# A graph layer rebuilt around tiles of 128 consecutive edges

### What is the reference?

```python
theta = x[dst] - x[src]
w = sigmoid(relu(theta @ W1 + b1) @ W2 + b2)
agg = segment_sum(w * theta, dst, num_segments=n_nodes)
indeg = segment_sum(ones((n_edges, 1)), dst, num_segments=n_nodes)
out = layernorm(x + agg + indeg * (x @ W4 + b4))
```

### Which lines change?

Tiles are now 128 consecutive edges, one on each partition, and a batch is seven tiles; four batches make a chunk of 3584 edges. All edge numbers are loaded once, in rows, and transposed on TensorE into `src_at`, `dst_at` and `rel`. The first stage also writes the three bf16 parts of every node to device memory (`parts_of`); a batch loads those of 42 nodes, 126 rows in all, so that one matmul a tile gives the own side. The destinations are spread over 126 partitions by a DMA (`dst_rows`), from which ScalarE makes `hot_ne`. The scaling moves from ScalarE to VectorE, one instruction a batch; the logit is a product and a reduction for a whole batch. The table's rows are stored whole, 1 KB each, through a ring in on-chip memory. All loops over chunks are unrolled. A path for graphs that don't fit the windows stays as it was, apart from the test that asks for it.

```diff
-B = 4
-NB = 7
-K = B * NB
+BT = 7
+NB = 4
+K = BT * NB
 CHUNK = K * P
+NEAR = 42
+WK = 3 * NEAR
...
+        def load_ids(sp, raw, ids, done):
+            cut = z.blocks * P * P
+            sp.dma_start(raw[:, 0:z.blocks, :], ids[0:cut].rearrange("(b t p) -> t b p", t=P, p=P)).then_inc(done, 16)
...
+        def turn_ids(pe, n, raw, cast, turned, placed, banks):
...
+                last = nc.tensor.transpose(banks[n % 2][:, i * P:i * P + rows_here],
+                                           raw[0:rows_here, b + i, :].bitcast(FP32), ident[0:rows_here, 0:rows_here])
...
+        def table_store(sp, g):
+            slot, _ = ring(g)
+            sp.wait_ge(q_copied, g + 1)
+            sp.dma_start(in_table(table, g), rows[0:z.tp, slot * GT:(slot + 1) * GT, :]).then_inc(table_out[slot], 16)
+
+        def parts_store(sp, g):
+            s, _ = stages(g)
+            sp.wait_ge(low_ready, g + 1)
+            sp.dma_start(parts_of.rearrange("(p i m) f -> p i m f", i=z.each, m=3)[:, g * GT:(g + 1) * GT, :, :],
+                         stage[0:z.tp, s, :, :, :]).then_inc(parts_out[s], 16)
...
         def table_sync(sp):
+            for g in range(z.groups + 2):
+                if g < z.groups:
+                    table_store(sp, g)
+                if g >= 2:
+                    parts_store(sp, g - 2)
+                    if g - 2 + RING < z.groups:
+                        table_load(sp, g - 2 + RING)
...
         def table_scalar(act):
-            each = z.nodes // COPIES
-            for n in range(COPIES):
-                act.dma_start(table[n * each:(n + 1) * each, F:2 * F], x[n * each:(n + 1) * each, :])\
-                    .then_inc(table_out, 16)
...
+            copy_xT(0)
+            for g in range(z.groups + 1):
+                if g + 1 < z.groups:
+                    copy_xT(g + 1)
+                if g < z.groups:
+                    copy_q(g)
+                    high(g)
+                if g:
+                    mid(g - 1)
...
+        def load_parts(sp, g):
+            buf = g % (2 * NB)
+            row = sp.value_load(near_row[0:1, g:g + 1], min_val=0, max_val=3 * z.last_near)
+            sp.dma_start(parts[0:WK, buf, :], parts_of[bass.ds(row, WK), :]).then_inc(parts_in[buf], 16)
+
+        def load_dst_rows(sp, c):
+            n, lo = edges_of(c), c * CHUNK
+            sp.dma_start(dst_rows[0:WK, c % 2, 0:n],
+                         dst[lo:lo + n].rearrange("(a e) -> a e", a=1).to_broadcast([WK, n]))\
+                .then_inc(rows_of_dst_in[c % 2], 16)
...
         def windows_gpsimd(pool):
...
+            pool.wait_ge(src_placed, len(turns))
+            wait_for_table(pool)
+            pool.sem_inc(pool_gate, 1)
+            for g in range(all_batches):
+                if g >= NB:
+                    pool.wait_ge(scaled, g - NB + 1)
+                    pool.sem_inc(pool_gate, 1)
+                for t in range(tiles_of(g)):
+                    nc.gpsimd.indirect_dma_start(
+                        gath[:, (g % NB) * BT + t, :], None, table,
+                        bass.IndirectOffsetOnAxis(ap=src_at[:, g * BT + t:g * BT + t + 1], axis=0))\
+                        .then_inc(gathered[g % NB], 16)
...
         def windows_tensor(pe):
-            def spread(k, j):
...
+            def own_side(g):
...
+                for t in range(tiles_of(g)):
+                    last = nc.tensor.matmul(ps_z[b][:, t, :], hot_ne[0:WK, b, t * P:(t + 1) * P],
+                                            parts[0:WK, buf, :], start=True, stop=True)
...
         def windows_scalar(act):
...
-            def scale_rows(k, j):
...
+            def distance(g):
...
+                nc.scalar.activation(away[0:WK, b, 0:n], dst_rows[0:WK, q, j * BATCH:j * BATCH + n], ACT.Abs,
+                                     bias=neg_ids[0:WK, g:g + 1]).then_inc(away_ready, 1)
...
         def windows_vector(dve):
...
+            def difference(g):
...
+                v.tensor_tensor(diff[:, b, 0:n, :], ps_z[b][:, 0:n, :], gath[:, lo:lo + n, 0:F],
+                                ALU.subtract).then_inc(z_read, 1)
+
+            def weigh(g):
...
+                v.scalar_tensor_tensor(diff[:, b, 0:n, :], diff[:, b, 0:n, :], 0.0,
+                                       w2_rows[:, :].rearrange("p (a f) -> p a f", a=1).to_broadcast([P, n, F]),
+                                       ALU.max, ALU.mult).then_inc(relu_ready, 1)
+
+            def add_logit(g):
...
+                v.tensor_reduce(logit[:, b, 0:n], diff[:, b, 0:n, :], AX.X, ALU.add).then_inc(logit_ready, 1)
...
+            def scale_rows(g):
+                b, n, lo = g % 2, tiles_of(g), (g % NB) * BT
+                dve.wait_ge(wgt_ready, g + 1)
+                v.tensor_tensor(scaled_x[:, b, 0:n, 0:F], gath[:, lo:lo + n, F:2 * F],
+                                scaled_x[:, b, 0:n, F:F + 1].to_broadcast([P, n, F]), ALU.mult).then_inc(scaled, 1)
...
+            for g in range(all_batches):
+                c, j = divmod(g, NB)
+                difference(g)
+                weigh(g)
+                if j == 0 and c:
+                    take_sums(c - 1)
+                add_logit(g)
+                one_hot_rows(g)
+                scale_rows(g)
```

More of the change, by code:

```diff
@@ L31 @@
 EPS = 1e-5
+ROUND = 12582912.0
+BT = 7
+NB = 4
+K = BT * NB
+CHUNK = K * P
+BATCH = BT * P
+NEAR = 42
+WK = 3 * NEAR
+SW = F + 2
+GT = 4
+RING = 13
+STAGES = 4
+GU = 4
+ZR = 10
 class Sizes:
@@ L40, in __init__ @@
         self.chunks = edges // CHUNK
+        self.batches = self.chunks * NB
         left = edges - self.chunks * CHUNK
-        self.tail_parts = left // B
+        assert 0 < left <= BATCH
+        self.left = left
+        self.full_tiles = edges // P
+        self.last_rows = edges - self.full_tiles * P
+        assert 0 < self.last_rows < P
+        self.tiles = self.full_tiles + 1
+        self.tail_tiles = self.tiles - self.chunks * K
+        self.blocks = self.full_tiles // P
+        self.block_left = self.full_tiles - self.blocks * P
         self.last_base = nodes - P
-        assert left == self.tail_parts * B and 0 < self.tail_parts <= P
-        assert self.chunks % 2 == 1 and self.chunks >= 5
+        self.last_near = nodes - NEAR
         self.gp = max(n for n in range(1, P) if edges % (n * GU) == 0 and nodes % (n * GU) == 0)
@@ L49, in __init__ @@
         self.node_tiles = nodes // self.gp
-        self.groups = [(r, min(B * P, nodes - r)) for r in range(0, nodes, B * P)]
-        self.loads = [(r, min(2 * B * P, nodes - r)) for r in range(0, nodes, 2 * B * P)]
-B = 4
-NB = 7
-K = B * NB
[L58 to L71, removed]
+        self.tp = max(n for n in range(1, P + 1) if nodes % (n * GT) == 0)
+        self.each = nodes // self.tp
+        self.groups = self.each // GT
 class Chain:
@@ L86, in wait @@
 def wait(eng, sem, value):
-    if not (isinstance(value, int) and value <= 0):
+    if value > 0:
         eng.wait_ge(sem, value)
@@ new lines, in build @@
+        raw_dst = sb("raw_dst", [P, z.blocks + 1, P], I32)
+        src_at = sb("src_at", [P, z.tiles], I32)
+        dst_at = sb("dst_at", [P, z.tiles])
+        rel = sb("rel", [P, z.tiles], BF16)
+        first_i = sb("first_i", [P, z.batches + NB], I32)
+        near_i = sb("near_i", [P, z.batches + NB], I32)
+        near_row = sb("near_row", [P, z.batches + NB], I32)
+        near_f = sb("near_f", [P, z.batches + NB])
+        neg_ids = sb("neg_ids", [P, z.batches + NB])
+        base_i = sb("base_i", [P, z.chunks + 1], I32)
@@ new lines, in build @@
+        xT = sb("xT", [P, 2, GT * P])
+        parts = sb("parts", [P, 2 * NB, F], BF16)
+        away = sb("away", [P, 2, BATCH], BF16)
+        hot_ne = sb("hot_ne", [P, 2, BATCH], BF16)
+        hot_en = sb("hot_en", [P, 2, BT, P])
+        diff = sb("diff", [P, 2, BT, F])
+        logit = sb("logit", [P, 2, BT])
+        scaled_x = sb("scaled_x", [P, 2, BT, SW])
+        stage = raw_src[:, :, :].bitcast(BF16).rearrange("p a b -> p (a b)")[:, 0:STAGES * GT * 3 * F]\
+            .rearrange("p (s t m f) -> p s t m f", s=STAGES, t=GT, m=3)
@@ L199, in build @@
         ps_hid = ps("ps_hid", [P, 512])
+        ps_rel = [ps_z[n][:, 0:GT, :].rearrange("p t f -> p (t f)") for n in range(2)]
+        ps_ids = [[ps_sum, ps_win], [ps_log, ps_hid]]
         const_in = sem("const_in")
         iota_done = sem("iota_done")
+        const_chain = sem("const_chain")
         const_done = sem("const_done")
[L205 to L216, removed]
-        rel_ready = sem("rel_ready")
-        parts_ready = sem("parts_ready")
-        rel_spread = sem("rel_spread")
+        src_in = sem("src_in")
+        dst_in = sem("dst_in")
+        firsts_out = sem("firsts_out")
+        first_in = sem("first_in")
+        ids_clear = sem("ids_clear")
+        src_cast = sem("src_cast")
+        dst_cast = sem("dst_cast")
+        src_turned = sem("src_turned")
+        dst_turned = sem("dst_turned")
+        src_placed = sem("src_placed")
```

(237 more changed lines are left out.)

668 lines of the change are left out of this document (273 added, 395 removed).

### What did one profiled run look like?

How to read it: one execution, slowest core, us unless ns; L and a number is a source line. 1 busy time by engine, 2 the same in 40 slices (tenths; PEclk the granted TensorE clock), 3 DMA queues, 4 the chain that set the end, 5 groups by cost and what they waited for, 6 DMA issues and landing times.

```text
span 4247.3 us, 78401 instructions
## 1 busy us (share of the span) xinstructions
PE 2450.9 (58%) x20220; PEld 2238.6 (53%) x20220; DVE 2585.3 (61%) x12167; ACT 2254.2 (53%) x5785; POOL 3130.7 (74%) x3231
## 2 busy tenths in 40 slices
PE   3555555555656555555555556555555565555554
PEld 3455555555555555555555555555555555555554
DVE  1566666666666666666666666666666666666665
ACT  1555555555555555555555555555555555555554
POOL 0777777777777777777777777777777777777775
PEclk9788877777777777887777877778887777778777
DMA  6333333333333333333333333333333333333332
GB/s 181 108 107 108 108 108 108 107 108 108 109 108 107 108 108 108 108 109 108 108 108 108 109 108 108 108 108 108 107 108 108 108 108 108 108 107 107 109 108 83
DMA packets 277964, 463.28 MB, mean 109 GB/s; under 512 B 106688, under 2 KB 174544, under 8 KB 277664
## 3 DMA queue, kind: packets, MB, share of 16 engines
q0 software_dynamic: 154944, 422.61, 34.8%
q1 hardware_dynamic: 110200, 31.73, 3.2%
q10 hardware_dynamic: 12520, 6.40, 0.5%
HBM read 446.49 MB, written 20.40 MB: 110 GB/s over the span
## 4 chain that ended last, share of the span: by engine, by line
POOL 72%; issue 23%; ACTq 1%; POOLq 1%; PE 1%; DVE 0%; DMA 0%; ACT 0%; SPq 0%; DVEq 0%
POOL gath L454 72%; ACTq L397 1%; POOLq L89 1%; PE ps_z L379 1%; POOLq L452 0%; PE ps_rel L387 0%; DMA b_rows<-in_L_gnn_b 0%; DMA gath<-table,src_i 0%; POOLq L269 0%; PE ps_sum L495 0%; SPq L423 0%; DVE diff L675 0%; POOLq L447 0%; DVE diff L667 0%; POOLq L448 0%
## 5 line engine op out<-in xcount | busy, mean ns | idle before, releaser
L454 POOL DMA_INDIRECT gath<-table,src_i x3224 | 3129.9, 971 | 1089.8 <-issue 981.5
L495 PE MATMUL ps_sum<-scaled_x,hot_en 128*128 128x131 f32 x6448 | 1240.3, 351 | 1131.3 <-DVE hot_en L682 1131.3
L495 PEld LDWEIGHTS ps_sum<-scaled_x,hot_en 128*128 128x128 f32 x6448 | 1090.6, 252 | 1219.2 <-issue 1187.4
L667 DVE TENSOR_TENSOR diff<-ps_z,gath 128x512 f32<-128x512 f32 x806 | 557.6, 692 | 1394.5 <-DMA gath<-table,src_i 1113.6
L567 ACT ACTIVATE scaled_x<-gath,wgt 128x129 f32<-128x129 f32 x3224 | 1023.5, 389 | 0.1
L480 PE MATMUL ps_z<-part,hot_ne 128*128 128x128 bf16 x9672 | 899.6, 260 | 14.6 <-ACT hot_ne L553 9.7
L559 ACT ACTIVATE wgt<-logit,b_col 128x4 f32<-128x4 f32 x806 | 237.8, 295 | 1249.5 <-DVE diff L675 1249.3
L546 ACT ACTIVATE away<-ps_rel,neg_row_no 128x512 bf16<-128x512 f32 x806 | 553.0, 686 | 526.7 <-PE ps_rel L468 514.5
L480 PEld LDWEIGHTS ps_z<-part,hot_ne 128*128 128x128 bf16 x9672 | 788.0, 121 | 29.7 <-issue 22.2
L675 DVE SCALAR_TENSOR_TENSOR diff<-diff,w_rows 128x128 f32<-128x128 f32 x3224 | 753.9, 289 | 23.5
L553 ACT ACTIVATE hot_ne<-away,ones_col 128x512 bf16<-128x512 bf16 x806 | 569.4, 706 | 0.1
(11 more groups left out here) (70 smaller groups left out, 988.5 us busy)
## 6 DMA issues: line engine op xcount, KB each, us to landing
gath<-table,src_i POOLq DMA_INDIRECT x3224
window<-in_x SPq DMA_DIRECT2D x116, 64.0 KB, 1.9
out<-yout SPq DMA_DIRECT2D x116, 64.0 KB
table<-in_x ACTq DMA_DIRECT2D x4, 1562.5 KB
all_rows<-in_x SPq DMA_DIRECT2D x12, 512.0 KB, 11.8
table<-all_rows SPq DMA_DIRECT2D x24, 256.0 KB
first_i<-in_dst SPq DMA_DIRECT2D x116, 0.5 KB, 2.7
src_i<-in_src SPq DMA_DIRECT2D x115, 14.0 KB
```

Source lines behind the costliest of these rows:

```text
L454: nc.gpsimd.indirect_dma_start(gath[0:parts, t, 0:2 * F], None, table, bass.IndirectOffsetOnAxis(ap=src_i[0:parts, k.parity, t:t + 1], axi ...
L495: last = nc.tensor.matmul(ps_sum[:, 0:SW], hot_en[:, b, t, :], scaled_x[:, b, t, :], start=False, stop=(stop and t == B - 1))
L667: nc.vector.tensor_tensor(diff[:, b, :, :], ps_z[b][:, :, :], gath[:, j * B:(j + 1) * B, 0:F], ALU.subtract).then_inc(z_read, 1)
```

### What were the times without the change?

| | before |
| --- | --- |
| median time of three runs | 4245.85 us |
| profiled execution | 4249.27 us |
| its span | 4247.3 us |
| instructions | 78,401 |
| TensorE busy / weight loads | 2450.9 us (58%) / 2238.6 us (53%) |
| VectorE | 2585.3 us (61%) |
| ScalarE | 2254.2 us (53%) |
| GpSimd | 3130.7 us (74%) |
| granted TensorE clock, mean | 0.776 |
| read from and written to device memory | 446.49 MB, 20.40 MB |
| chain that ended last | GpSimd 72%, issue 23% |

### Did it help?

New time over old: 1.142, so slower.

The kernel after takes 4850.45 us (median of 8 runs, 4842.73 to 4855.18) against 4246.17 us before in the same comparison; the ratio is 1.142, 95% interval 1.1408 to 1.1433. It is 604 us slower. The profiled execution took 4841.07 us, its span is 4839.2 us.

The account below looks back on a forecast made before the run. The prediction took GpSimd's gathers to bound the kernel from first to last. It summed 4246 + 36 (later start) - 1 - 15 (gather time taken back) = 4266 us, range 4200 to 4340 us.

Parts of the forecast that it names:

- GpSimd's gathers bind from the first to the last: Gathers from 109.4 to 4220.0 us, 1.275 us each, were taken to set the pace, with no other engine behind their idle time.
- VectorE has 6 us of passes in 8.9 us of gathers, so it runs underneath, and a gather keeps its price: Per batch, VectorE's five 896-column passes were estimated at 6 us against 8.9 us for seven gathers, which go on setting the pace.
- 80 us of the gathers lie above their median, of which 15 us come back: Gather time above the 946 ns median was put at 80 us; fewer waits (461 batches for 806) might recover 15 us.
- The transfers that spread the destinations may lengthen some gathers: Spreading destinations by DMA adds 1.8 MB a chunk, which might lengthen some gathers; no separate time was given.
- First gather at about 145 us, 36 us later: First stage: about 32 MB at 258 GB/s, some 125 us, behind loads and ScalarE's copies, delays the first gather 36 us.
- Unrolling gives little, some 40 ns a gather: Chunk loops: the first chunk, already outside the loop, took 26.47 us for 29 gathers against 26.78 us for 28 inside.

### Why was the prediction wrong?

The change was forecast to cost 20 us and cost 604 us. The main cause of the measured outcome is that VectorE's long passes with two SBUF inputs hold up GpSimd's gathers: moving one input of each of the three passes to PSUM, with everything else left, brought the kernel from 4850.45 to 4349.37 us and the mean gather from 1101 to 948 ns. The second cause is the first stage, whose transfers over 125 partitions kept the 16 DMA engines busy to a share of 0.32, as 5 of them would: cutting each into 112 and 13 partitions, with nothing else changed, raised the share to 0.86 and moved the first gather from 282.2 to 141.7 us and the time to 4697.87 us (one run). With both edits the kernel took 4207.08 us, under the 4241.99 us of the kernel before on that chip.

- **GpSimd's gathers bind from the first to the last: right.** In the trace after, the gap between two gathers is 0.30 us throughout (0.32 at most), and none waits for a buffer. The part behind the last gather stayed at 27 us, as the sum had it.
- **VectorE has 6 us of passes in 8.9 us of gathers, so it runs underneath, and a gather keeps its price: the step that failed.** It counted VectorE as an engine that runs underneath, by its busy time and the semaphores. No semaphore says that a gather waits for a pass. But a gather that starts 0.1 us into a pass of 1.09 us with two SBUF inputs took 1.82 us, one that starts 0.7 us into it 1.21 us, and one that starts inside a pass with an input in PSUM 0.95 us. So the path was right and the price of a gather on it wrong: from start to start it took 1.406 us (4530.0/3222) and not 1.275.
- **80 us of the gathers lie above their median, of which 15 us come back: wrong in sign and reason.** These 80 us were put down to waits and transfers. In the kernel before they were already such collisions: 605 gathers of 1.00 us or more, 73 us together, nearly all ending 0.81 to 0.82 us behind a pass with two SBUF inputs. Batches of seven tiles made passes of 0.29 and 0.69 us into passes of 1.08 to 1.12 us, and the scaling came over from ScalarE, where it held up none, as a third. That gave 702 such gathers and 498 us. A wait grows with the pass that causes it (0.12 us in the mean before, 0.71 after), so larger VectorE instructions cost GpSimd time here.
- **The transfers that spread the destinations may lengthen some gathers: not what happened, as far as is known.** A kernel that makes them for the first two chunks only, and so leaves out the own side of the difference after these (about 200 MB less), still took 4728.05 us in one run. With all of them, and one input of each pass in PSUM, gathers came every 1.2525 us. Of the 113 us that this run was below the profiled execution after (4841.07 us), 102 us are fewer waits behind passes (519 gathers for 702) and 10 us an earlier start; why there are fewer is not settled.
- **First gather at about 145 us, 36 us later: a term mis-sized by 137 us.** The rate was wrong: 258 GB/s was read from a stretch of the kernel before in which the DMA engines' share was 0.89, and 115 GB/s at a share of 0.32 was measured. Once the transfers were cut, with the bytes the same, the stage ran at 270 GB/s, and the first gather started at 141.7 us, 32 us later than in the kernel before.
- **Unrolling gives little, some 40 ns a gather: right, though the 40 ns was misread.** The gap of 0.30 us and the median of 946 ns did not move. The 40 ns came from dividing a stretch's busy time by a count in which gathers cut by the stretch's edges stand as whole ones (26.47/29 = 0.913 us, less than the shortest gather of 942 ns). From start to start, the first chunk's gathers took 1.259 us and all others 1.276.

The Trainium skill, in "SBUF — State Buffer", section "Who interferes with whom", says that a VectorE instruction with two SBUF inputs contends with a GpSimd instruction that reads SBUF. The Trainium skill, on the same page, section "SBUF: two separate sides", says that whichever of the two starts first has the shared ports for its whole instruction, and the other waits. The trace agrees for the gathers that come second, which take their row numbers from SBUF and end 0.82 us after the pass. For a pass that comes second it doesn't: beside the 291 gathers that began with it and were not held, the one-hot pass took 1.138 us in place of 1.081, 0.06 us more, and not the 0.95 us of the whole gather. In "SBUF — State Buffer", section "Who interferes with whom", the Trainium skill infers that such a tensor-tensor pass does not hold up descriptor generation. Here the scaling, a tensor-tensor pass, made gathers of 1.70 us from 0.95; which step of a gather waits the trace does not show.

The Trainium skill, in "DMA: Bandwidth & Descriptors", section "Why a DMA increments its semaphore by 16 and not by 1", says that a transfer issued by SyncE is spread over the largest number of engines up to 16 that divides the slowest dimension (longer than 1) of both its sides. For 125 partitions that is 5, or 0.31 of 16, and the trace shows 0.32; for 112 it is 16, and with the cut the share was 0.86.

### What carries over to other kernels?

When GpSimd's gathers bind, look at how their durations are spread, not at the mean: a tail above a steady median, lined up against VectorE's passes on the timeline, shows a wait that no semaphore and no releaser names. Such a wait scales with the length of the passes that read two inputs from SBUF, so there one input belongs in PSUM, or the work on another engine, before passes are made longer. And before a rate is taken from one stretch for another, compare the partition counts of the transfers: a DMA share that stays near a simple fraction of 16 (here 0.32), while SyncE sits 6 to 7 us in one issue, is a reason to cut a transfer into better counts and measure again.

### What did the runs show of the hardware?

- A gather that meets a two-input pass ends 0.81 to 0.82 us after that pass, whatever the pass (0.29 us long before, 1.09 us after). Since an undisturbed one takes 0.946 us, the part that waits begins, as an estimate, about 0.13 us into it. A reduction of 128x896 with one input, or a pass with one input in PSUM, holds up none.
- Of a gather and a two-input pass that begin together, the gather went first: 291 of 293 that began within 0.025 us of the one-hot pass took 0.95 us, and the pass 1.138 us in place of 1.081.
- Moving an input from SBUF to PSUM cost the passes nothing: 1086, 1080 and 1079 ns in place of 1091, 1116 and 1081. The 1116 ns is the one-hot pass, which gathers held up.
- The gathers fall into step with the passes. After a gather held by the logit's product, the next one starts 0.82 + 0.30 us behind that pass's end, and the one-hot pass starts 1.106 us behind it, so the two begin together (243 of the 293 above). That gather is not held, and the one after it starts 0.2 us into the scaling pass and is: 286 of the 287 gathers held there had such a predecessor.
- 25 MB in transfers over 125 partitions moved at 115 GB/s and a share of 0.32; cut in 112 and 13, at 270 GB/s and 0.86.
